# Projections of q and k one unit earlier, and v's projection and the value result's turns one unit later, in a two-layer attention kernel

## The chip, the core and the metric

The kernel runs on one core of a Trainium2 chip. The metric is device microseconds of one execution, lower is better. Each time below is of one core.

A core has a TensorE (PE, the matrix engine; PEld is its weight load), a VectorE (DVE), a ScalarE (ACT), a GpSimd (POOL) and a SyncE (SP), here used to issue DMAs. Each engine works through its own list of instructions in order; they meet by semaphores only. So an instruction that waits holds up everything behind it on its engine.

## What is computed

```
x = layernorm(x + attention(x))              # layer 1: causal, 16 batches of 256 tokens, D = 128, 16 heads of 8
h = layernorm(x; ln1)                        # layer 2
q, k, v = h@wq + bq, h@wk + bk, h@wv + bv
x = x + softmax(q k^T / sqrt(8)) v @ wo + bo # not causal
e = argmax(layernorm(x; ln2) @ gate_w + gate_b)     # one of 8 experts per token
x = layernorm(x + relu(hn2 @ w1[e] + b1[e]) @ w2[e] + b2[e])
```

In the first layer q, k and v have no bias and the output is `ctx @ Wo + bo`. The inner layernorm keeps scale and shift of its own (ln1, ln2).

## The kernel before

**Jobs and slots.** A job is the attention of one batch in one layer: jobs 0 to 15 are layer 1, jobs 16 to 31 layer 2. `run_slots` walks over slots n = -4 to 33. In slot n the engines work at once on several jobs: the exponentials and the value product of job n, the row maxima of job n+1 (and the first half of n+2), v's projection of n+1, the projections of q and k of job n+4, and the output projection, residual and layernorm of job n-1. In layer 2 also the gate's routing of n-2 and n-3.

**Halves and units.** Each slot has two halves hf (8 heads each), and each half has units u: 6 in the first layer, 8 in the second (`UNITS`). A unit is one bank of scores for the maxima (PE `max_matmul`, L484, with mask products L491 in layer 1; DVE `reduce_unit`, L949, reads it) and one bank of scores for the exponentials (PE `exp_matmul`, L522; ACT `exp_unit`, L784, reads it). There are two banks of each kind, so PE may begin unit u only when DVE has reduced and ACT has exponentiated unit u-2 (`max_wait`, `exp_wait`). In layer 1 POOL also masks each unit of the exponentials (`mask_unit`, L1278). Behind u = 5 and behind the next half's u = 1 PE multiplies the exponentials with v (`probs_v`, L553).

**Side work.** All other work is hung behind a unit by hand, with `if u == ... and hf == ...`, on each engine. For this change these chains matter:

- q and k of job n+4: PE turns the input (`turn_x`, L593), ACT copies it (`copy_xT`), PE projects q and then k (`score_qk`, L601), ACT rounds both to bf16 (`first_qk`, L821 in layer 1, L824 in layer 2), DVE takes the remainder (`rest_qk`, L958 and L962), ACT rounds that (`second_qk`, L832), POOL takes the third part (`third_qk`, L1303), SP stores them. Before, they stand in half 1 at u = 2 (turn), 2 (copy), 4 and 5 (projections), 5 (first), 6 (rest), 6 (second).
- The maxima: POOL splits them into three bf16 parts (`split_max`, L1291 to L1297), PE turns these (`turn_max`, L566, at u = `MAX_TURN`: 2 in layer 1, 3 in layer 2), ACT copies them (`copy_max`, L799).
- v of job n+1: `score_v` (L574, same bank ps_mv as `turn_max`, so it waits for `copy_max`), then DVE `copy_v` (L979, L981). Before, at `MAX_TURN` + 1 and + 2.
- The value result of job n-1, second half: ACT `copy_acc` (L840), PE `turn_o` (L611, at u = 2), DVE `invert_denominators` (L990) and `scale_o` (L999), PE `turn_oo` (L618), ACT `copy_ooT` (L846), PE `project` (L625), DVE `add_residual`, `y_statistics`, `y_mean_var` (L1015, L1024, L1031). `LATE_O` sets the units of those between.
- Layer 1 on POOL in half 1: `y_deviation` at u = 2, `add_bias` at u = 3, `deviation_of_normed` (L1328 to L1336) behind the mask of u = 5, and then the next slot's `split_max`. In layer 2 `make_rows` (L1356 to L1370) stands at u = 4 of half 1, ahead of that `split_max`.

A table entry such as `MAX_TURN[n < B]` takes the second number in layer 1 and the first in layer 2.

## Time and profile before

| | us |
|---|---|
| median of 3 runs | 701.51 (697.69 to 705.75) |
| the profiled execution | 696.18 |
| its span in the trace | 694.3 |
| mean granted clock | 0.959 of full speed |

| engine | busy us | share |
|---|---|---|
| PE | 574.8 | 83% |
| DVE | 485.5 | 70% |
| POOL | 436.1 | 63% |
| ACT | 413.8 | 60% |

The program has five stretches: start-up to 61 us, layer 1 to 240 us in slots of 14.88 us, the passage between the layers to 307 us, layer 2 in slots of 17.84 us to 506 us and 16 us after that, and then the last jobs and the experts from 598 us. Slot times are read from the distance of the same instruction in neighbouring slots. Engines that have idle time in a slot are named in the rows with what released them: "[0.99 <-DVE negmax L949]" is an idle time of 0.99 us that ended when that work ended. Where an instruction waited for two engines, the one that ended last by the trace is named, which need not be the one that it was waiting for.

### The profile page before, as it was taken

To read this page: it belongs to the slowest core of one execution; us is meant where nothing else is said; L and a number is where in the kernel's file an instruction comes from. 1 tells how busy PE (TensorE), PEld (TensorE's weight loads), DVE (VectorE), ACT (ScalarE), POOL (GpSimd) and SP (SyncE) were. 2 spreads that over 40 slices of the span, in tenths; PEclk is the share of its full clock that TensorE was granted. 3 is DMA by queue.
4 is the path that set the end of the run, shared out by engine and by line. 5 is a ranking of instruction groups with operands and counts; after the bars stand their busy time and mean duration, and the time that the engine had idled before them with its cause. 6 is when DMAs were issued, how large, how long until landed. Compare 5 with 4: busy or idle time off the path is not lost.

```text
span 694.3 us, 18832 instructions
## 1 busy us (share of the span) xinstructions
PE 574.8 (83%) x6008; PEld 339.3 (49%) x6009; DVE 485.5 (70%) x1368; ACT 413.8 (60%) x974; POOL 436.1 (63%) x958
## 2 busy tenths in 40 slices
PE   3699999998999999797888888888888883599992
PEld 1355555555555554343443343343433341599992
DVE  4355777777777776977788887887888825277672
ACT  2125666666666665666666666666676671377772
POOL 7025777777777886734565666666665575177774
PEclk9999999999999998989999999999999996699997
DMA  4635797465454453634344444444443001433320
GB/s 121 123 79 133 162 183 164 96 122 115 104 126 94 95 119 85 112 83 93 83 93 89 103 101 101 101 102 102 101 87 79 26 25 55 131 90 91 93 68 12
DMA packets 76627, 68.49 MB, mean 99 GB/s; under 512 B 10724, under 2 KB 67703, under 8 KB 76544
## 3 DMA queue, kind: packets, MB, share of 16 engines
q1 hardware_dynamic: 67632, 55.79, 37.8%
q10 hardware_dynamic: 5952, 4.73, 2.8%
q0 software_dynamic: 2960, 6.91, 2.7%
q8 instruction: 47, 0.77, 0.5%
q14 instruction: 36, 0.29, 0.2%
HBM read 44.36 MB, written 22.71 MB: 97 GB/s over the span
## 4 chain that ended last, share of the span: by engine, by line
PE 70%; DVE 11%; issue 7%; ACT 5%; POOL 4%; DMA 2%; SPq 1%; DVEq 0%; POOLq 0%
PE ps_acc L553 15%; PE ps_max L484 14%; DVE negmax L949 7%; PE ps_max L491 6%; PE ps_x L601 6%; PE ps_max L746 4%; PE ps_acc L611 3%; PE ps_mv L574 3%; PE ps_acc L625 3%; PE ps_acc L758 3%; PE ps_exp L522 2%; DVE rest L962 2%; PE ps_exp L746 2%; PE ps_acc L618 2%; PE ps_mv L758 2%
## 5 line engine op out<-in xcount | busy, mean ns | idle before, releaser
L949 DVE TENSOR_REDUCE negmax<-ps_max 128x2 f32<-128x512 f32 (+1 forms) x448 | 302.5, 683 | 125.1 <-PE ps_max L491 69.3
L784 ACT ACTIVATE probs<-ps_exp 128x512 f32<-128x512 f32 x448 | 258.7, 594 | 97.1 <-PE ps_exp L522 90.0
L484 PE MATMUL ps_max<-qk_ops 61*128 61x256 bf16 (+1 forms) x1024 | 176.9, 270 | 67.1 <-DVE negmax L949 39.9
L522 PE MATMUL ps_exp<-qk_ops 64*128 64x256 bf16 (+1 forms) x1024 | 168.0, 266 | 2.1 <-ACT probs L784 1.7
L484 PEld LDWEIGHTS ps_max<-qk_ops 61*128 61x128 bf16 x1024 | 64.3, 97 | 153.4 <-issue 79.0
L553 PE MATMUL ps_acc<-probs,v_aug 128*32 128x256 f32 (+1 forms) x2048 | 128.3, 369 | 0.2 <-ACT probs L784 0.2
L1278 POOL TENSOR_SCALAR_AFFINE_SELECT probs<-probs 128x256 f32<-128x256 f32 (+1 forms) x192 | 90.4, 482 | 51.7 <-ACT probs L784 50.7
L553 PEld LDWEIGHTS ps_acc<-probs,v_aug 128*32 128x32 f32 x2048 | 54.5, 111 | 53.3 <-issue 23.5
L491 PE MATMUL ps_max<-causal_g,shifted_b 64*128 64x256 bf16 (+2 forms) x384 | 80.1, 291 | 0.0
L522 PEld LDWEIGHTS ps_exp<-qk_ops 64*128 64x128 bf16 x1024 | 62.8, 95 | 7.0 <-ACT probs L784 5.4
L1291 POOL CAST m_parts<-negmax 128x16 bf16<-128x16 f32 x64 | 12.6, 196 | 79.5 <-DVE negmax L949 79.4
L1474 POOL DMA_INDIRECT out_dram<-zout,tokens x39 | 39.5, 1012 | 18.7 <-issue 13.1
L601 PE MATMUL ps_x<-xT,w_in 128*128 128x256 f32 x128 | 48.2, 464 | 0.9 <-ACT xT L809 0.9
L1378 POOL DMA_INDIRECT rows_dram<-rows,slot_u x32 | 33.1, 1036 | 22.2 <-DVE slot_u L1111 16.6
L491 PEld LDWEIGHTS ps_max<-causal_g,shifted_b 64*128 64x128 bf16 x384 | 36.8, 102 | 4.6
L1303 POOL TENSOR_TENSOR parts<-rest,parts 128x512 bf16<-128x512 f32 x32 | 37.0, 1156 | 2.9 <-ACT parts L832 2.9
L840 ACT ACTIVATE oT<-ps_acc 128x256 f32<-128x256 f32 x64 | 24.6, 384 | 21.1 <-PE ps_acc L553 21.1
L832 ACT ACTIVATE parts<-rest 128x512 bf16<-128x512 f32 x32 | 20.1, 629 | 23.7 <-DVE rest L958 13.6
L746 PE MATMUL ps_max<-tT,wt 128*128 128x128 f32 x208 | 30.3, 292 | 1.5 <-issue 1.1
L611 PE MATMUL ps_acc<-ident,oT 128*128 128x128 f32 x128 | 29.0, 310 | 2.7 <-ACT oT L840 2.7
L902 ACT ACTIVATE midT<-ps_max,wt 128x128 f32<-128x128 f32 x104 | 29.5, 367 | 2.7 <-PE ps_max L746 2.0
L601 PEld LDWEIGHTS ps_x<-xT,w_in 128*128 128x128 f32 x128 | 21.0, 204 | 20.1 <-issue 18.0
(144 smaller groups left out, 950.1 us busy)
## 6 DMA issues: line engine op xcount, KB each, us to landing
parts_dram<-parts SPq DMA_DIRECT2D x32, 384.0 KB, 3.4
qk_ops<-parts_dram SPq DMA_DIRECT2D x64, 192.0 KB
qk_ops<-parts_dram SPq DMA_DIRECT2D x64, 128.0 KB
trow<-rows_dram SPq DMA_DIRECT2D x39, 130.0 KB, 2.0
qk_ops<-parts_dram SPq DMA_DIRECT2D x64, 64.0 KB
x_dram<-yn SPq DMA_DIRECT2D x16, 129.0 KB, 6.1
xin<-x_dram SPq DMA_DIRECT2D x16, 129.0 KB, 2.4
xin<-in_L_attn_x_dram SPq DMA_DIRECT2D x16, 128.0 KB, 2.8
```

What stands on the lines that cost most here:

```text
L484: last = nc.tensor.matmul(bank[:, a * nk:(a + 1) * nk], q_ops[at:at + MAX_ROWS, r, h, blk * P:(blk + 1) * P], k_ops[at:at + MAX_ROWS, r, h ...
L491: last = nc.tensor.matmul(cols, shifted_b[at:at + ROWS_G, (1 - lo) * ROWS_G:(1 - lo) * ROWS_G + P], mask, start=False, stop=(a == n_parts ...
L522: last = nc.tensor.matmul(bank[:, w * nq:(w + 1) * nq], k_ops[at:end, r, h, kb * P:(kb + 1) * P], q_ops[at:end, r, h, q0:S], start=(w == 0 ...
L553: last = nc.tensor.matmul(ps_acc[hf][32 * w:32 * w + 32, q0:S], v_aug[:, p, kb, h, :], rhs, start=(g == 0), stop=(g == 3), skip_group_chec ...
L601: last = nc.tensor.matmul(ps_x[:, t * S:(t + 1) * S], w_in[:, layer_of(k), t], xT[:, k % AHEAD], start=True, stop=True, skip_group_check=True)
L611: last = nc.tensor.transpose(ps_acc[hf][:, blk * P:(blk + 1) * P], oT[:, hf, blk * P:(blk + 1) * P], ident[:])
L746: last = nc.tensor.matmul(bank[:, c * P:(c + 1) * P], wt[:, t % 3, c * P:(c + 1) * P], tT[:, t % 3], start=True, stop=True, skip_group_che ...
L784: nc.scalar.activation(probs[:, hf, u], ps_exp[u % 2][:], ACT.Exp, scale=SCALE).then_inc(exp_done, 1)
L949: nc.vector.tensor_reduce(dst, src, AX.X, ALU.max, negate=True).then_inc(max_reduced, 1)
L1278: nc.gpsimd.affine_select(out=v, in_=v, compare_op=ALU.is_ge, fill=zero_fill, base=0, pattern=pattern, channel_multiplier=-1).then_inc(mas ...
L1303: nc.gpsimd.tensor_tensor(parts[:, p, 2:4], rest[:], parts[:, p, 1:5:3], ALU.subtract).then_inc(qk_split, 1)
L1474: nc.gpsimd.indirect_dma_start(out=out_rows, out_offset=bass.IndirectOffsetOnAxis(ap=tokens[:, t % 6], axis=0), in_=zout[:, r], in_offset= ...
```

## The change

`turn_x` and `copy_xT` move from u = 2 to u = 1 in half 1, `score_qk` from u = 4, 5 to u = 3, 4, `first_qk` from 5 to 4 and `rest_qk` from 6 to 5, there ahead of layer 1's `normalise_y`. This holds in both layers. `second_qk` stays at u = 6. In the second layer, in half 0, `turn_o` moves from u = 2 to 3 (`O_TURN`), `score_v` from 4 to 5 and `copy_v` from 5 to 6 (`V_TURN`), and `LATE_O` from 5 to 6, which moves `invert_denominators`, `scale_o`, `turn_oo`, `copy_ooT` and `project` by one unit each. Nothing is added or removed.

```diff
-LATE_O = (5, 4)
+V_TURN = (5, 3)
+O_TURN = (3, 2)
+LATE_O = (6, 4)
@@ PE
-                    if u == 2 and hf == 1 and is_job(n + 4):
+                    if u == 1 and hf == 1 and is_job(n + 4):
                         turn_x(i, par, n)
...
-                    if u == 2 and hf == 0 and is_job(n - 1):
+                    if u == O_TURN[n <= B] and hf == 0 and is_job(n - 1):
                         turn_o(i, par, n, -1, 1)
-                    if u == MAX_TURN[n < B] + 1:
-                        if hf == 0 and is_job(n + 1):
-                            score_v(i, par, n)
+                    if u == V_TURN[n < B] and hf == 0 and is_job(n + 1):
+                        score_v(i, par, n)
...
-                    if u in (4, 5) and hf == 1 and is_job(n + 4):
-                        score_qk(i, par, n, u - 4)
+                    if u in (3, 4) and hf == 1 and is_job(n + 4):
+                        score_qk(i, par, n, u - 3)
@@ ACT
-                    if u == 2 and hf == 1 and is_job(n + 4):
-                        copy_xT(i, par, n)
...
+                        if hf == 1 and is_job(n + 4):
+                            copy_xT(i, par, n)
...
-                    if u == 5 and hf == 1 and is_job(n + 4):
+                    if u == 4 and hf == 1 and is_job(n + 4):
                         first_qk(i, par, n)
@@ DVE
-                        if u == MAX_TURN[n < B] + 2 and is_job(n + 1):
+                        if u == V_TURN[n < B] + 1 and is_job(n + 1):
                             copy_v(i, par, n)
...
+                        if u == 5 and is_job(n + 4):
+                            rest_qk(i, par, n)
                         if u == 5 and is_job(n - 1) and layer_of(n - 1) == 0:
                             normalise_y(i, par, n)
-                        if u == 6 and is_job(n + 4):
-                            rest_qk(i, par, n)
```

The order on VectorE in a slot of the second layer, half 1, from the reduction of unit 4 to the next slot's first two. Line numbers after the change are higher by one on this engine (by two on TensorE). Before:

```order
L949 TENSOR_REDUCE negmax<-ps_max 128x2
L990 RECIPROCAL rden<-ps_acc 128x16
L949 TENSOR_REDUCE negmax<-ps_max 128x2
L999 TENSOR_TENSOR o<-ps_acc,rden 128x2x64
L949 TENSOR_REDUCE negmax<-ps_max 128x2
L962 SCALAR_TENSOR_TENSOR rest<-ps_x,bqk,parts 128x256 x2
L949 TENSOR_REDUCE negmax<-ps_max 128x2 x2
L1100 TENSOR_TENSOR at<-ps_x,base 128x16
```

After the change, at the same place:

```order
L950 TENSOR_REDUCE negmax<-ps_max 128x2
L991 RECIPROCAL rden<-ps_acc 128x16
L950 TENSOR_REDUCE negmax<-ps_max 128x2
L1000 TENSOR_TENSOR o<-ps_acc,rden 128x2x64
L963 SCALAR_TENSOR_TENSOR rest<-ps_x,bqk,parts 128x256 x2
L950 TENSOR_REDUCE negmax<-ps_max 128x2 x3
L1101 TENSOR_TENSOR at<-ps_x,base 128x16
```

The remainder of q and k has passed the reduction of unit 6 and now stands right behind the scaling of o.

The order on TensorE in the same half, from `turn_o` on. Each unit of the second layer is two products of `max_matmul` and two of `exp_matmul`, and ps_x takes q's and then k's projection. Before:

```order
L611 MATMUL ps_acc0<-ident,oT 128x128 x2
L484 MATMUL ps_max0<-qk_ops 128x256
L522 MATMUL ps_exp0<-qk_ops 128x256
L484 MATMUL ps_max0<-qk_ops 128x256
L522 MATMUL ps_exp0<-qk_ops 128x256
L601 MATMUL ps_x<-xT,w_in 128x256
L484 MATMUL ps_max1<-qk_ops 128x256
L522 MATMUL ps_exp1<-qk_ops 128x256
L484 MATMUL ps_max1<-qk_ops 128x256
L522 MATMUL ps_exp1<-qk_ops 128x256
L553 MATMUL ps_acc1<-probs,v_aug 32x256 x8
L601 MATMUL ps_x<-xT,w_in 128x256
```

After the change:

```order
L613 MATMUL ps_acc0<-ident,oT 128x128 x2
L603 MATMUL ps_x<-xT,w_in 128x256
L486 MATMUL ps_max0<-qk_ops 128x256
L524 MATMUL ps_exp0<-qk_ops 128x256
L486 MATMUL ps_max0<-qk_ops 128x256
L524 MATMUL ps_exp0<-qk_ops 128x256
L603 MATMUL ps_x<-xT,w_in 128x256
L486 MATMUL ps_max1<-qk_ops 128x256
L524 MATMUL ps_exp1<-qk_ops 128x256
L486 MATMUL ps_max1<-qk_ops 128x256
L524 MATMUL ps_exp1<-qk_ops 128x256
L555 MATMUL ps_acc1<-probs,v_aug 32x256 x8
```

k's projection has passed unit 5 and the value product behind it, q's has passed unit 4.

The order on TensorE in half 0 of the second layer, behind the value product of unit 5. Before, with v's projection already done:

```order
L553 MATMUL ps_acc0<-probs,v_aug 32x256 x8
L618 MATMUL ps_acc1<-ident,o 128x128 x2
L484 MATMUL ps_max0<-qk_ops 128x256
L522 MATMUL ps_exp0<-qk_ops 128x256
L484 MATMUL ps_max0<-qk_ops 128x256
L522 MATMUL ps_exp0<-qk_ops 128x256
L625 MATMUL ps_acc1<-w_out,ooT 128x128 x2
L643 MATMUL ps_x<-gate_w_sb,hnT 128x8 x2
```

After the change:

```order
L576 MATMUL ps_mv<-w_in,xT 128x128 x2
L486 MATMUL ps_max0<-qk_ops 128x256
L524 MATMUL ps_exp0<-qk_ops 128x256
L486 MATMUL ps_max0<-qk_ops 128x256
L524 MATMUL ps_exp0<-qk_ops 128x256
L620 MATMUL ps_acc1<-ident,o 128x128 x2
L645 MATMUL ps_x<-gate_w_sb,hnT 128x8 x2
L486 MATMUL ps_max1<-qk_ops 128x256
L524 MATMUL ps_exp1<-qk_ops 128x256
L486 MATMUL ps_max1<-qk_ops 128x256
L524 MATMUL ps_exp1<-qk_ops 128x256
L627 MATMUL ps_acc1<-w_out,ooT 128x128 x2
```

v's projection now stands between the value product and unit 6, the turn of o behind unit 6, and between that turn and the output projection lie the gate and all of unit 7.

## Rows read from the trace of the kernel before

**Rows 1.** Windows, one slot each: span, busy per engine (count), granted clock, DMA share, GB/s

```profile
195.38:210.26 14.88, 13.89 (x176) 8.22 (x174) 11.08 (x30) 9.50 (x21) 11.11 (x28) 1.00 0.50 111
255.35:273.19 17.84, 16.42 (x171) 9.05 (x169) 11.38 (x31) 9.82 (x22) 12.37 (x30) 0.81 0.41 91
396.65:414.49 17.84, 14.66 (x163) 7.18 (x161) 14.70 (x42) 12.22 (x27) 11.69 (x23) 1.00 0.44 100
414.49:433.44 18.95, 15.96 (x162) 7.47 (x161) 14.87 (x42) 12.27 (x27) 11.69 (x23) 0.91 0.40 93
532.85:548.84 15.99, 13.06 (x155) 6.34 (x155) 13.32 (x40) 10.82 (x22) 9.37 (x21) 1.00 0.11 30
```

**Rows 2.** Timeline: start, duration, engine, instruction, [idle before]; a first-layer slot's end

```profile
198.05 0.23 PE L484 MATMUL ps_max<-qk_ops 61*128 61x128 bf16 x1
198.49 0.60 ACT L784 ACTIVATE probs<-ps_exp 128x512 f32<-128x512 f32 x1 [0.70 <-PE ps_exp L522]
198.82 0.99 POOL L1278 TENSOR_SCALAR_AFFINE_SELECT probs<-probs 128x256 f32<-128x256 f32 x2
199.49 0.70 PE L601 MATMUL ps_x<-xT,w_in 128*128 128x256 f32 x2
...
200.22 0.60 ACT L821 ACTIVATE parts<-ps_x 128x512 bf16<-128x512 f32 x1 [1.14 <-PE ps_x L601]
...
200.85 0.69 DVE L958 TENSOR_TENSOR rest<-ps_x,parts 128x512 f32<-128x512 f32 x1 [0.64 <-ACT parts L821]
...
201.58 0.63 ACT L832 ACTIVATE parts<-rest 128x512 bf16<-128x512 f32 x1 [0.76 <-DVE rest L958]
...
202.16 0.22 POOL L1297 TENSOR_TENSOR m_parts<-m_rest,m_parts 128x16 bf16<-128x16 f32 x1
...
202.84 0.27 PE L484 MATMUL ps_max<-qk_ops 61*128 61x256 bf16 x1 [0.99 <-DVE negmax L949]
...
203.31 0.24 PE L566 MATMUL ps_mv<-ident_b,m_parts 128*48 128x128 bf16 x1
```

**Rows 3.** Timeline at the end of a second-layer slot

```profile
400.19 0.70 PE L601 MATMUL ps_x<-xT,w_in 128*128 128x256 f32 x2
...
400.93 0.84 ACT L824 ACTIVATE parts<-ps_x,bqk 128x256 bf16<-128x256 f32 x2 [1.00 <-PE ps_x L601]
...
401.86 0.87 DVE L962 SCALAR_TENSOR_TENSOR rest<-ps_x,bqk,parts 128x256 f32<-128x256 f32 x2
...
402.39 0.27 PE L484 MATMUL ps_max<-qk_ops 61*128 61x256 bf16 x1 [0.96 <-ACT probs L784]
...
402.76 0.63 ACT L832 ACTIVATE parts<-rest 128x512 bf16<-128x512 f32 x1 [0.51 <-DVE rest L962]
...
404.01 0.27 PE L484 MATMUL ps_max<-qk_ops 61*128 61x256 bf16 x1 [0.91 <-DVE negmax L949]
```

**Rows 4.** Timeline, the following slot's half 0: TensorE's other waits

```profile
405.92 0.44 PE L611 MATMUL ps_acc<-ident,oT 128*128 128x128 f32 x2 [0.18 <-ACT oT L840]
407.55 0.49 PE L574 MATMUL ps_mv<-w_in,xT 128*128 128x128 f32 x2 [0.23 <-ACT m_rows L799]
412.84 0.27 PE L484 MATMUL ps_max<-qk_ops 61*128 61x256 bf16 x1 [0.59 <-DVE negmax L949]
```

**Rows 5.** Timeline of second-layer slots that have no q and k to project

```profile
532.25 0.24 PE L566 MATMUL ps_mv<-ident_b,m_parts 128*48 128x128 bf16 x1 [0.64 <-POOL m_parts L1297]
537.36 0.69 DVE L949 TENSOR_REDUCE negmax<-ps_max 128x2 f32<-128x512 f32 x1 [0.84 <-PE ps_max L484]
540.91 0.24 DVE L1031 BATCH_NORM_AGGREGATE mv_y<-st_y 128x2 f32<-128x6 f32 x2
548.24 0.24 PE L566 MATMUL ps_mv<-ident_b,m_parts 128*48 128x128 bf16 x1 [0.63 <-POOL m_parts L1297]
```

**Rows 6.** Timeline, half 0 of the second layer: VectorE's `at` beside GpSimd's third part

```profile
405.01 1.16 POOL L1303 TENSOR_TENSOR parts<-rest,parts 128x512 bf16<-128x512 f32 x1
405.04 1.16 DVE L1104 TENSOR_TENSOR at<-at,onehot_b 128x16 f32<-128x16 f32 x1
```

## The prediction

> **What bounds the kernel now.** I read the windows slot by slot first, then the timeline at the end of a slot in each layer, then the waits of TensorE inside a slot, and last the slots that have no q and k to project. The reader is to see that no engine is full and that TensorE is the one that most others wait for. In a slot of layer 1 it is busy 13.89 of 14.88 us, in one of layer 2 14.66 of 17.84 us; VectorE's 14.70 us stand beside that [rows 1].
>
> In layer 1 nearly all of the missing time is one hole at the slot's end. k's projection starts at 199.49, its rounding on ScalarE at 200.22, the remainder on VectorE at 200.85, the second rounding at 201.58, and only behind that may ScalarE exponentiate the next slot's unit 0, which TensorE needs for unit 2. It goes on at 202.84, after 0.99 us of idle [rows 2]. The trace names VectorE's reductions there; the first of them was over in time, and the exponential is what I take the wait to be for.
>
> In layer 2 the same chain leaves two holes. Unit 0 waits 0.96 us for the exponential of unit 6, which stood behind the first rounding. Unit 1 waits 0.91 us, by my reading for the exponential of unit 7, which stood behind the second rounding at 402.76 [rows 3]. Half 0 has three more: 0.18 us for the copy of the value result, 0.23 us for `copy_max` in front of v's projection, 0.59 us for a reduction that comes late after the output projection waited for its copy [rows 4]. Together these are 2.87 us of a slot of 17.84.
>
> Slots without q and k take 15.99 us [rows 1]. There TensorE waits 0.63 us at `turn_max` for the split maxima [rows 5], so a loop through GpSimd is closed: `turn_max`, TensorE's half 0, VectorE's residual and moments, GpSimd's deviation, bias, rows and split, `turn_max` again. Its pieces are 5.11 us from `turn_max` to the reduction of unit 7 (532.25 to 537.36), 3.55 us to the moments (540.91) and 7.33 us to the next `turn_max` (548.24) [rows 5].
>
> **The change, part one: q and k in layer 2** (12 slots, n = 16 to 27). Nothing is added, so each cost is a shift. k's projection begins where unit 5 and the value product stood, about 1.3 us earlier: its start goes from 400.19 to 398.87. Projection to rounding is 0.74 us (400.19 to 400.93) and the rounding 0.84 [rows 3], so it ends at 400.45. VectorE is by then just behind the reduction of unit 5 and the scaling of o, at about 400.75; the remainder of 0.87 us ends at 401.6, then follow the reductions of units 6 and 7. ScalarE has unit 6's exponential behind it at 401.8 (TensorE scores that unit at the same time as before, and an exponential takes 0.6 us), so the second rounding starts there, for 402.76 before [rows 3]. It, the exponential of unit 7 and TensorE's unit 1 follow each other as before, each about 0.93 us earlier: unit 1 at 403.08 in place of 404.01 [rows 3]. Unit 0 gains almost nothing (402.3 for 402.39), since the remainder now stands ahead of the reduction that it needs.
>
> **Part two: v and the value result in layer 2.** `turn_o` comes behind unit 3, when the copy is long done (0.18). v's projection comes behind the value product, when `copy_max` is long done (0.23). Between `turn_oo` and `project` now lie the gate and unit 7, where before unit 6 alone lay there, so the wait for the copy shrinks to nearly nothing. The reduction of unit 7 comes earlier by about as much. I take 0.95 of the 1.00 us in [rows 4]. Two things go the other way: `turn_o` (0.44 us on TensorE [rows 4]) now stands behind `turn_max` instead of ahead of it, and `copy_v`'s four small instructions, by my estimate 0.6 us, stand between the reductions of units 6 and 7. Both lie in the loop through GpSimd.
>
> Without that loop the slot would be 17.84 - 0.93 - 0.95 = 15.96 us, and a little under it where the reductions also come closer. With it: ahead of the reduction of unit 7 VectorE idled 0.84 us [rows 5]. TensorE scores that unit ahead of the output projection now, and `copy_v` fills 0.6 us of the idle time, so 0.2 us is what the loop can win: 15.99 - 0.2 = 15.8 us. The two limits nearly agree; I take **15.9 us, a gain of 1.95 us a slot**. The ends are 15.6 (both parts full) and 16.9 (only part one works).
>
> One term could spoil this. VectorE's `at` took 1.16 us, starting 0.03 us after GpSimd's third part began and ending as it ended [rows 6]. In the new order I find `at` at 404.1, while GpSimd's `make_rows` and split, which stay where they were, keeps the third part from starting before 405.0. So I count `at` as short. If it stayed at 1.16 us, unit 4 would wait about 0.5 us, 6 us in all. The Trainium skill, SBUF — State Buffer, section "SBUF: two separate sides", says that an instruction of VectorE with two inputs in SBUF and one of GpSimd exclude each other, and that whichever starts first keeps the ports. By that rule the order decides, as in my sum; a view of these 1.16 us as the operation's own cost would make the sum 6 us larger.
>
> **Part three: q and k in layer 1** (n = 0 to 11). TensorE's gate moves forward: the second rounding would start at about 200.97 instead of 201.58, so unit 2 at 202.23 instead of 202.84. But k's projection now stands ahead of unit 5, and its rounding ahead of the exponential of unit 5. The projection starts at 198.05, the rounding 0.73 us later at 198.78, and the exponential behind it at 199.31 instead of 198.49 [rows 2]. GpSimd masks that unit (the second of the pair that ends at 199.81) and then works through `deviation_of_normed` and `split_max` without a gap, to 202.38. The exponential now ends at 199.91, the mask (0.6 us) 0.81 us later than before, and all behind it moves too, to 203.19. `turn_max` stood at 203.31 [rows 2], and so could come at 203.24 at the earliest. What was slack of 0.93 us is used up, and the 0.61 us won at unit 2 are lost again at `turn_max`, one instruction group later. I take 0.05 us a slot, 0.6 us in all. The ends: 0.6 us a slot gained (7 us) if the mask is not held up, 0.25 us a slot lost (3 us) if GpSimd is later than I have it.
>
> **Part four, the rest.** The start-up slots have no gain: there too the reduction of unit 5 is later by as much as the projection is earlier. Slots 12 to 15 mix the layers: 0.25 us each for two, 0.5 us each for two. The interval into slot 16 has half of the new order: 1.5 us. Slots 28 to 31 gain 0.2 us each by the loop above, of which I count two. Copies, DMAs and SyncE: the parts of q and k are stored behind `load_max` as before and are needed a slot later, so they stay hidden; were they not, the maxima of half 1 would wait.
>
> **Sum**, against the profiled execution of 696.18 us: 11 full intervals x 1.95 = 21.5, and 1.5 + 0.6 + 0.5 + 1.0 + 0.4 = 4.0, so 25.5 us less: 670.7 us. That execution lies 5.3 us under the median of the three runs (701.51). Against the median the forecast is **676.0 us**.
>
> **Rivals.**
>
> - *Layer 1 gains in full* (the mask is not the bound): 7 us less, 669. For it: GpSimd's spans are rough. Against: its list there has no gap.
> - *The value turns bring nothing*, because the loop through GpSimd keeps their time and `turn_o` and `copy_v` have moved into it: layer 2 at about 16.9 us a slot, 11 us less gain, 687. For it: TensorE waits at `turn_max` already where there is no q and k [rows 5].
> - *No change to speak of.* The hole moves instead of closing: the remainder on VectorE now comes ahead of the reduction of unit 6, and unit 0 waits for that as long as it now waits at unit 1. That needs the remainder to end 1 us later than worked out. 695 to 705.
> - *Slower*, by the mask in layer 1. If GpSimd's chain reached `turn_max` not at 203.24 but d later, each of about 14 slots would lose d; it decides above d = 1.8 us, if layer 2 gains as said. The trace has nothing of that size. With layer 2 gaining only 0.3 us a slot, d = 0.5 us would do: 710.
> - *The clock.* TensorE fell to half speed several times in layer 2 after busy stretches: one slot of each three takes 18.95 us at a granted 0.91, for 17.84 [rows 1], and in the passage one took 17.84 at 0.81, for 14.88. If all of these went, 9 us more would be won: 667. The Trainium skill, TensorE: Matmul & The Clock Gate, section "What's actually happening", says that activity releases the throttle; by it fuller slots should have fewer such falls. Against it the rows of the slots: the full layer 1 slot runs at 1.00 and the next fuller one at 0.81 [rows 1]. If the falls became twice as many, 5 us would be lost: 681.
>
> **How the numbers follow.** Chances: forecast (670 to 682) 0.55; layer 1 in full or clock falls gone 0.15; value turns bring nothing, or more clock falls, 0.17; no change 0.07; slower 0.06. Leaving out the last two and the far end of the second, the range is 666 to 689 us. About 1% is what a measurement here can tell from no change. Faster by over 1% is under 694.5 us: the first three cases, 0.87. Within 1%: 0.07. Slower: 0.06.
>
> **What would show it.** Right: slots in layer 2 at 15.7 to 16.1 us, unit 1's wait after a slot's end down to about 0.5 us, `turn_max` of half 0 waiting shortly for GpSimd, `at` at 0.3 us. In layer 1 slots of 14.8 to 14.9 us, with the idle time moved from unit 2 to `turn_max`, and the exponential of unit 5 right behind the first rounding. Wrong: layer 1 slots under 14.5 or over 15.1 us, layer 2 slots over 16.5 us, `project` still waiting for its copy, or a granted clock under 0.93.

## The result, and the profile after

| | before | after |
|---|---|---|
| median of the runs, us | 700.86 (697.69 to 705.75) | 658.87 (657.55 to 660.3) |
| the profiled execution, us | 696.18 | 657.55 |
| its span in the trace, us | 694.3 | 655.7 |
| mean granted clock | 0.959 | 0.973 |

The time is 0.9395 of before, with an interval of 0.9334 to 0.9457: 42 us less where 25.5 were forecast. 658.87 lies under the forecast range (666 to 689). The page of the kernel after, its totals, the row of the granted clock in 40 slices, and the chain of work that ended last:

```profile
span 655.7 us, 18832 instructions
...
PE 557.8 (85%) x6008; PEld 336.2 (51%) x6009; DVE 477.4 (73%) x1368; ACT 415.6 (63%) x974; POOL 435.8 (66%) x958
...
PEclk9999999999999999899999999999999995799997
...
PE 57%; POOL 20%; DVE 8%; issue 7%; ACT 4%; DMA 2%; SPq 1%; POOLq 0%; DVEq 0%
```

TensorE is busy 557.8 us for 574.8 before, with the same number of instructions. Between the start-up and the experts one slice of the clock row lies under 9, for two before; a fall of some 3 us inside a slice of 16 does not show there. GpSimd has 20% of the chain, for 4% before.

The windows, one slot each, answer to [rows 1]: a slot of layer 1, one where the layers pass over, one of layer 2. The columns are span, busy us of each engine (count), granted clock, DMA share, GB/s.

```profile
184.37:198.89 14.52, 13.74 (x175) 8.18 (x175) 11.13 (x29) 9.59 (x21) 11.09 (x29) 1.00 0.52 112
272.42:289.51 17.09, 14.36 (x156) 7.47 (x154) 14.60 (x35) 10.53 (x22) 12.83 (x31) 0.93 0.53 99
384.52:400.38 15.86, 14.14 (x161) 7.13 (x161) 14.11 (x42) 12.34 (x27) 11.68 (x24) 1.00 0.49 108
```

Layer 1 went from 14.88 to 14.52 us a slot (forecast 14.83), layer 2 from 17.84 to 15.86 (forecast 15.9).

Measured from one slot's first `turn_max` to another's, so that each stretch holds the same work, the two profiled executions compare like this, in us:

| stretch | before | after | gain | forecast |
|---|---|---|---|---|
| start to slot 1 | 69.35 | 68.17 | 1.2 | 0 |
| slots 1 to 11 | 163.73 | 159.76 | 4.0 | 0.6 |
| slots 12 to 16 (passage) | 83.83 | 77.61 | 6.2 | 3.0 |
| slots 17 to 27 | 198.99 | 174.17 | 24.8 | 21.5 |
| slots 28 and 29 | 32.34 | 31.72 | 0.6 | 0.4 |
| the rest | 146.06 | 144.27 | 1.8 | 0 |
| sum | 694.3 | 655.7 | 38.6 | 25.5 |

The end of a layer 1 slot in the timeline of the kernel after answers to [rows 2]. The columns are start, duration, engine, instruction, [idle before it, and who ended it].

```profile
191.66 0.24 PE L568 MATMUL ps_mv<-ident_b,m_parts 128*48 128x128 bf16 x1
...
192.31 0.44 PE L613 MATMUL ps_acc<-ident,oT 128*128 128x128 f32 x2
...
192.59 0.60 PE L603 MATMUL ps_x<-xT,w_in 128*128 128x256 f32 x2
...
193.12 0.23 PE L486 MATMUL ps_max<-qk_ops 61*128 61x128 bf16 x1
...
193.77 0.70 PE L603 MATMUL ps_x<-xT,w_in 128*128 128x256 f32 x2
...
195.00 0.59 ACT L785 ACTIVATE probs<-ps_exp 128x512 f32<-128x512 f32 x1
...
195.11 1.18 POOL L1279 TENSOR_SCALAR_AFFINE_SELECT probs<-probs 128x256 f32<-128x256 f32 x2
...
196.68 0.63 ACT L833 ACTIVATE parts<-rest 128x512 bf16<-128x512 f32 x1 [1.09 <-DVE rest L959]
...
197.94 0.27 PE L486 MATMUL ps_max<-qk_ops 61*128 61x256 bf16 x1 [0.37 <-ACT probs L785]
...
198.62 0.22 POOL L1298 TENSOR_TENSOR m_parts<-m_rest,m_parts 128x16 bf16<-128x16 f32 x1
...
198.89 0.24 PE L568 MATMUL ps_mv<-ident_b,m_parts 128*48 128x128 bf16 x1 [0.41 <-POOL m_parts L1298]
```

The wait of 0.99 us at unit 2 is 0.37 now, and `turn_max` waits 0.41 us for GpSimd's split, where it did not wait before. That is the exchange that the prediction described. Its size was not: the slot came out 0.36 us shorter instead of 0.05.

The end of a layer 2 slot answers to [rows 3] and [rows 6]. 400.38 begins the next slot.

```profile
393.54 0.70 PE L603 MATMUL ps_x<-xT,w_in 128*128 128x256 f32 x2
...
397.00 0.27 PE L486 MATMUL ps_max<-qk_ops 61*128 61x256 bf16 x1 [0.86 <-DVE negmax L950]
...
397.70 0.27 PE L486 MATMUL ps_max<-qk_ops 61*128 61x256 bf16 x1
...
398.60 0.73 POOL L1371 TENSOR_TENSOR rows<-yg,ln_all 128x256 f32<-128x256 f32 x1
398.72 0.63 DVE L1105 TENSOR_TENSOR at<-at,onehot_b 128x16 f32<-128x16 f32 x1
...
400.38 0.24 PE L568 MATMUL ps_mv<-ident_b,m_parts 128*48 128x128 bf16 x1 [0.74 <-POOL m_parts L1298]
```

Unit 0 still waits 0.86 us, unit 1 (397.70) no longer waits (the prediction had it at about 0.5 us still), and `turn_max` waits 0.74 us for the split. In the whole slot these two waits of 0.86 and 0.74 us are the only ones of TensorE over 0.15 us; before there were five with 2.87 us.

### The profile page after: what moved, and what is told of

Same layout as the page of the kernel before. It is cut to its first block, busy times and chain, and to the rows that moved or that the text cites. A ratio compares the mean times of both kernels' runs of the same rounds, so it can differ in the third digit from the quotient of the medians.

```text
span 655.7 us, 18832 instructions
## 1 busy us (share of the span) xinstructions
PE 557.8 (85%) x6008; PEld 336.2 (51%) x6009; DVE 477.4 (73%) x1368; ACT 415.6 (63%) x974; POOL 435.8 (66%) x958
## 4 chain that ended last, share of the span: by engine, by line
PE 57%; POOL 20%; DVE 8%; issue 7%; ACT 4%; DMA 2%; SPq 1%; POOLq 0%; DVEq 0%
PE ps_max L486 11%; PE ps_acc L555 8%; PE ps_max L493 5%; PE ps_max L747 4%; PE ps_x L603 3%; DVE negmax L950 3%; PE ps_mv L576 3%; PE ps_acc L759 3%; PE ps_acc L627 3%; POOL yn_rows L1363 3%; PE ps_acc L613 3%; PE ps_exp L747 2%; PE ps_exp L524 2%; PE ps_mv L759 2%; PE ps_acc L620 2%
## 5 line engine op out<-in xcount | busy, mean ns | idle before, releaser
L785 ACT ACTIVATE probs<-ps_exp 128x512 f32<-128x512 f32 x448 | 256.3, 594 | 100.0 <-PE ps_exp L524 95.1
L486 PE MATMUL ps_max<-qk_ops 61*128 61x256 bf16 (+1 forms) x1024 | 170.3, 267 | 40.3 <-DVE negmax L950 16.9
L524 PE MATMUL ps_exp<-qk_ops 64*128 64x256 bf16 (+1 forms) x1024 | 162.4, 263 | 0.9 <-ACT probs L785 0.6
L486 PEld LDWEIGHTS ps_max<-qk_ops 61*128 61x128 bf16 x1024 | 62.6, 96 | 124.0 <-issue 61.1
L555 PE MATMUL ps_acc<-probs,v_aug 128*32 128x256 f32 (+1 forms) x2048 | 124.5, 360 | 0.2 <-ACT probs L785 0.2
L603 PE MATMUL ps_x<-xT,w_in 128*128 128x256 f32 x128 | 45.3, 442 | 0.9 <-ACT xT L810 0.9
L1320 POOL TENSOR_SCALAR ve_y<-mv_y 128x2 f32<-128x2 f32 x32 | 7.4, 232 | 37.0 <-DVE mv_y L1032 37.0
L1210 DVE COPY wt<-w_all 128x644 f32 x39 | 19.8, 509 | 15.0 <-issue 8.9
```

Of the source, the lines that this page charges most:

```text
L486: last = nc.tensor.matmul(bank[:, a * nk:(a + 1) * nk], q_ops[at:at + MAX_ROWS, r, h, blk * P:(blk + 1) * P], k_ops[at:at + MAX_ROWS, r, h ...
L524: last = nc.tensor.matmul(bank[:, w * nq:(w + 1) * nq], k_ops[at:end, r, h, kb * P:(kb + 1) * P], q_ops[at:end, r, h, q0:S], start=(w == 0 ...
L555: last = nc.tensor.matmul(ps_acc[hf][32 * w:32 * w + 32, q0:S], v_aug[:, p, kb, h, :], rhs, start=(g == 0), stop=(g == 3), skip_group_chec ...
L603: last = nc.tensor.matmul(ps_x[:, t * S:(t + 1) * S], w_in[:, layer_of(k), t], xT[:, k % AHEAD], start=True, stop=True, skip_group_check=True)
L785: nc.scalar.activation(probs[:, hf, u], ps_exp[u % 2][:], ACT.Exp, scale=SCALE).then_inc(exp_done, 1)
```

## The experiments

Each table or row below that speaks of a slot measures it from `turn_max` to `turn_max`. Every kernel here computes everything. Each ratio is to runs of the kernel before made beside it, whose medians lie between 697.2 and 699.9 us (700.86 in the table above), so times in us of different experiments can differ by that much for no other reason.

### q and k alone

The kernel after with the value turns and v's projection put back:

```diff
-V_TURN = (5, 3)
-O_TURN = (3, 2)
-LATE_O = (6, 4)
+V_TURN = (4, 3)
+O_TURN = (2, 2)
+LATE_O = (5, 4)
```

> The changed kernel with the tables of v and of the value result put back (V_TURN (4, 3), O_TURN (2, 2), LATE_O (5, 4)); only q and k are moved. Theory one (the two parts act apart in layer 2, as my sum had it): slots of layer 1 stay at 14.52 us, those of layer 2 come to 17.84 - 0.93 = about 16.9 us, so about 12 us more than the changed kernel, 671 us, and up to 9 us more if TensorE's clock falls come back. Rival (the loop through GpSimd alone sets layer 2, the value turns brought nothing): slots of layer 2 at 15.9 us, 659 us.

Measured: 668.95 us (668.43 to 670.64), a ratio of 0.9588 [0.9543, 0.9633]. Windows of one slot in each layer:

```profile
184.16:198.68 14.52, 13.74 (x175) 8.19 (x175) 11.14 (x29) 9.59 (x21) 11.09 (x29) 1.00 0.54 116
389.88:406.40 16.52, 14.24 (x163) 7.17 (x161) 14.13 (x41) 12.22 (x26) 11.70 (x24) 1.00 0.49 109
```

Layer 1 comes from this part alone, as it must. In layer 2 the part is worth 17.84 - 16.52 = 1.32 us a slot where I had 0.93. The waits at units 0 and 1 fell from 1.87 us [rows 3] to 0.98 (0.83 and 0.15), so 0.89 us, as worked out. (The waits of half 0 are 0.18, 0.38 and 0.59 us; of these the 0.38 for `copy_max` was 0.23, and the time from `turn_max` to the next unit is shorter by the same 0.15.) The other 0.43 us are TensorE's own time. I had counted a shift only, and no saving there. `turn_o` and q's projection, now side by side, take 0.81 us to the next unit, for 0.40 and 0.63 apart: 0.22. `turn_x`, now right behind the value product, no longer parts two units, which take 0.54 us together for 0.33 and 0.32: 0.11. The last 0.1 us lies in units 6 and 7.

### v and the value result alone

The kernel after with the q and k steps one unit back, as before (`turn_x` and `copy_xT` at unit 2, `score_qk` at 4 and 5, `first_qk` at 5, `rest_qk` at 6):

```diff
-                    if u in (3, 4) and hf == 1 and is_job(n + 4):
-                        score_qk(i, par, n, u - 3)
+                    if u in (4, 5) and hf == 1 and is_job(n + 4):
+                        score_qk(i, par, n, u - 4)
```

> The kernel before with only v's projection and the value result's turns moved by one unit in layer 2. Theory one: layer 1 at 14.88 us a slot as before, layer 2 at 17.84 - 0.95 = about 16.9 us, so about 689 us, with fewer falls of TensorE's clock than before if these depend on how full the slots are. Rival (the holes at the slot's end are the whole gain): slots of layer 2 at 17.8 us, 700 us.

Measured: 685.77 us (680.48 to 687.58), 0.9811 [0.9743, 0.9878]. Layer 2 slots take 17.13 us, 0.71 less. The window of one slot, and all waits of TensorE in it:

```profile
400.96:418.09 17.13, 14.52 (x162) 7.21 (x160) 14.59 (x42) 12.31 (x27) 11.68 (x24) 1.00 0.50 105
```

```profile
402.00 0.28 PE L486 MATMUL ps_max<-qk_ops 61*128 61x256 bf16 x1 [0.43 <-ACT probs L785]
...
410.12 0.28 PE L486 MATMUL ps_max<-qk_ops 61*128 61x256 bf16 x1 [0.22 <-DVE negmax L950]
...
414.61 0.27 PE L486 MATMUL ps_max<-qk_ops 61*128 61x256 bf16 x1 [0.97 <-ACT probs L785]
...
416.23 0.27 PE L486 MATMUL ps_max<-qk_ops 61*128 61x256 bf16 x1 [0.91 <-DVE negmax L950]
```

The three waits of [rows 4] (0.18, 0.23, 0.59) are all gone, and two of 0.43 and 0.22 us stand at unit 4 of the two halves: behind `turn_max` and `turn_o` TensorE comes to it sooner, and in half 0 finds the exponential not ready. The waits of units 0 and 1 are untouched, 0.97 and 0.91 us. The two parts alone gain 1.32 + 0.71 = 2.03 us, together 1.98. So the parts add up almost exactly, though each was sized wrongly, by 0.39 too little and by 0.24 too much.

### `turn_o` ahead of `turn_max`

```diff
-O_TURN = (3, 2)
+O_TURN = (2, 2)
```

> The changed kernel with turn_o back at unit 2 in layer 2, ahead of turn_max, v and the rest as changed. Theory one (turn_o stands in the loop through GpSimd, behind the wait at turn_max): the slot of layer 2 loses its 0.37 us, 15.86 to about 15.5 us, 16 slots, 654 us. Rival (the copy of the value result comes late for unit 2, and TensorE's own list is as long as the loop): no change, 659 us.

Measured: 654.57 us (653.44 to 655.26), 0.9377 [0.9334, 0.9419].

```profile
384.25:399.75 15.50, 14.32 (x160) 7.04 (x160) 14.12 (x41) 12.22 (x26) 11.69 (x24) 1.00 0.52 112
```

```profile
398.97 0.44 PE L613 MATMUL ps_acc<-ident,oT 128*128 128x128 f32 x2 [0.18 <-ACT oT L841]
...
399.48 0.22 POOL L1298 TENSOR_TENSOR m_parts<-m_rest,m_parts 128x16 bf16<-128x16 f32 x1
...
399.75 0.24 PE L568 MATMUL ps_mv<-ident_b,m_parts 128*48 128x128 bf16 x1
```

The slot is 0.36 us shorter, which is `turn_o`'s time to the next unit. The step rests on this: the interval of its ratio overlaps that of the kernel after. The turn now fills the wait for the split, and the wait of 0.18 us for its copy is hidden in it. So the loop through GpSimd is the bound of layer 2 after the change, and `turn_o` behind `turn_max` lies in it, as the prediction's part two says.

### GpSimd's deviation behind the split

`deviation_of_normed` has four small instructions, 196.26 to 197.83 in the kernel after. They stand between the masks and the split. Here they come one half later, behind the split (with the job index and the waits moved along):

```diff
+                        if hf == 0 and is_job(n - 2) and layer_of(n - 2) == 0:
+                            deviation_of_normed(i, par, n)
...
-                    if u == 5 and hf == 1 and is_job(n - 1) and layer_of(n - 1) == 0:
-                        deviation_of_normed(i, par, n)
```

> The changed kernel with GpSimd's deviation_of_normed of layer 1 moved from behind the mask of unit 5 to behind the split of the maxima of the next slot's half 0. Theory one (GpSimd's list from that mask to the split holds turn_max and so the slot of layer 1): turn_max no longer waits 0.41 us, slots go from 14.52 to about 14.1 us, 12 to 14 slots, 653 us. Rival (unit 2 is held by ScalarE's exponential, and turn_max's wait only takes the slack behind it): slots at 14.5 us, 659 us. A worse rival: the store of layer 1's result is held back and the maxima's parts stand behind it on SyncE: over 660 us.

Measured: 651.71 us (651.06 to 654.47), 0.9343 [0.9295, 0.9391], and 14.07 us a slot in layer 1.

```profile
191.60 1.17 POOL L1279 TENSOR_SCALAR_AFFINE_SELECT probs<-probs 128x256 f32<-128x256 f32 x2
...
193.56 0.22 POOL L1298 TENSOR_TENSOR m_parts<-m_rest,m_parts 128x16 bf16<-128x16 f32 x1
...
194.42 0.27 PE L486 MATMUL ps_max<-qk_ops 61*128 61x256 bf16 x1 [0.37 <-ACT probs L785]
...
194.89 0.24 PE L568 MATMUL ps_mv<-ident_b,m_parts 128*48 128x128 bf16 x1
```

The split is done at 193.78, a microsecond ahead of `turn_max`, which no longer waits. The 0.45 us gained are that wait (0.41) and little else. This shows that GpSimd's list of mask, deviation and split held the layer 1 slot after the change. Here too the slots tell it (14.07 for 14.52), as the intervals of the ratios overlap. With both of the last two edits:

> Both single steps together, on the changed kernel: deviation_of_normed behind the split in layer 1, turn_o at unit 2 in layer 2. They act in different layers, so they should add: 658.9 - 7.2 - 4.3 = 647.4 us, slots of 14.07 and 15.50 us. Rival (what one frees the other already freed): 651 us.

Measured: 648.57 us (648.42 to 651.21), 0.9288 [0.9228, 0.9349], slots of 14.08 and 15.50 us. GpSimd has 4% of the chain again:

```profile
PE 67%; DVE 13%; issue 8%; ACT 4%; POOL 4%; DMA 2%; SPq 1%; DVEq 0%; ACTq 0%; POOLq 0%
```

### What layer 1 gained: the turn next to the projection

In the kernel after, `turn_o` (192.31) and q's projection (192.59) stand next to each other and take 0.81 us to the start of unit 4 (193.12). Before, apart, they took 0.37 us (from 196.40) and 0.63 us (from 197.42 to 198.05, [rows 2]):

```profile
196.40 0.44 PE L611 MATMUL ps_acc<-ident,oT 128*128 128x128 f32 x2
196.77 0.23 PE L484 MATMUL ps_max<-qk_ops 61*128 61x128 bf16 x1
...
197.42 0.70 PE L601 MATMUL ps_x<-xT,w_in 128*128 128x256 f32 x2
```

If this saving of 0.19 us is what brought the mask forward, parting them must take it back. In this kernel the turn stands behind unit 2 in layer 1:

```diff
-                    if u == 3:
+                    if u == (2 if n < B else 3):
                         if hf == 1 and is_job(n):
                             turn_o(i, par, n, 0, 0)
```

> The kernel after, with one edit for layer 1: the first value result of a slot is turned behind unit 2 (next to the split maxima) and no longer behind unit 3, directly ahead of q's projection. Everything is computed. In the kernel after, unit 3's turn and q's projection stand next to each other and take 0.81 us from the start of the turn to unit 4 (192.31 to 193.12); apart, in the kernel before, they took 0.37 + 0.63 = 1.00. Theory (the 0.36 us that layer 1 gained per slot come from this 0.2 us, by which k's projection, the exponential of unit 5, its mask and the split end earlier than I had them): k's projection 0.2 us later after turn_max of half 1 (+2.3 for +2.11), the exponential of unit 5 at +3.5 for +3.34, layer 1 slots at 14.70 us. Rival (the gain comes from elsewhere, as from a shorter GpSimd list): slots stay at 14.52. Layer 2 stays at 15.86. Whole profile 2 us over the kernel after by the theory, 0 by the rival.

Measured: 663.3 us in one run (profile after: 657.55), layer 1 slots of 14.73 us, layer 2 slots of 15.87. The timeline at the end of such a slot:

```profile
194.47 0.24 PE L568 MATMUL ps_mv<-ident_b,m_parts 128*48 128x128 bf16 x1
...
195.49 0.70 PE L603 MATMUL ps_x<-xT,w_in 128*128 128x256 f32 x2
...
196.77 0.70 PE L603 MATMUL ps_x<-xT,w_in 128*128 128x256 f32 x2
...
198.00 0.59 ACT L785 ACTIVATE probs<-ps_exp 128x512 f32<-128x512 f32 x1
...
201.90 0.24 PE L568 MATMUL ps_mv<-ident_b,m_parts 128*48 128x128 bf16 x1 [0.42 <-POOL m_parts L1298]
```

From `turn_max` of half 1 to k's projection it is 2.30 us for 2.11 after, to the exponential of unit 5 it is 3.53 for 3.34, to the next `turn_max` 7.43 for 7.23. The same 0.2 us runs through every step to the slot's time. It is not all that was missed: the slot with the two apart, 14.73 us, is still 0.10 shorter than the 14.83 forecast. Only 2.6 of this kernel's 5.7 us in the span lie in layer 1; 3.3 lie in the passage, where the falls of the clock differ (its slot 15 took 20.20 us here at a granted 0.75, 17.09 at 0.93 in the kernel after).

The other way round, the kernel before with `turn_o` moved from unit 3 to unit 4, directly ahead of q's projection:

```diff
-                    if u == 3:
+                    if u == 4:
                         if hf == 1 and is_job(n):
                             turn_o(i, par, n, 0, 0)
```

> The kernel before, with one edit for both layers: the first value result of a slot is turned behind unit 4, directly ahead of q's projection, and no longer behind unit 3. Everything is computed. Theory (fp32 products next to each other on TensorE cost 0.2 us less, and q's and k's chain ends the slot's wait): layer 1 slots 14.88 - 0.2 = 14.7 us; layer 2 slots 17.84 - 0.2 = 17.65, which would be half of what the move of q and k alone gained over my 0.93 us (1.32). Rival (adjacency is worth nothing by itself; what counted was the move): 14.88 and 17.84. A loss is possible where the later turn holds up VectorE's reciprocal ahead of the reduction of unit 5: up to 0.3 us a slot.

Measured: 698.71 us in one run. Layer 1 slots are 14.77 us, a gain of 0.11 of the 0.2 expected; layer 2 slots are 18.01, a loss of 0.17.

```profile
195.38 0.44 PE L611 MATMUL ps_acc<-ident,oT 128*128 128x128 f32 x2
...
195.65 0.60 PE L601 MATMUL ps_x<-xT,w_in 128*128 128x256 f32 x2
...
397.28 0.28 PE L484 MATMUL ps_max<-qk_ops 61*128 61x256 bf16 x1 [0.33 <-DVE negmax L949]
```

The two stand 0.27 us apart, as in the kernel after (0.28), and take 0.80 us to unit 5, so standing side by side gives its time here too. What takes it back is unit 4, which TensorE now reaches sooner, with the reduction of unit 2 not done. In layer 2 it waits 0.33 us for it (397.28), and unit 4 begins 0.89 us behind unit 3, exactly as before with the turn between them. So the turn had cost nothing where it stood; behind unit 4 it does, and from unit 4 to unit 5 it is 1.13 us for 0.96. That 0.17 is the whole loss. In layer 1 the hole ahead of unit 4 is only 0.08 us (194.65 to 194.73), which leaves 0.11 of the 0.2. The reciprocal, which the expectation feared for, did not hold VectorE up: it has no idle time before it in either layer.

### The clock

I had read the falls of TensorE's clock as following busy stretches. The kernel before falls to half speed three times in slots 17 to 27, at 368, 423 and 477 us, for some 3 us each time, in a slot of about 18.95 us in place of 17.84. To tell "too busy" from "too many holes", the next kernel is the one before with 12 small bf16 products added ahead of unit 0 and 12 ahead of unit 1 of half 0, in slots 17 on, whose result nobody reads:

```diff
+                    if hf == 0 and u in (0, 1) and n > B:
+                        for _r in range(12):
+                            nc.tensor.matmul(ps_mv[:, 2 * P:3 * P], ident_b[:], shifted_b[:, 0:P], start=True, stop=True,
+                                             skip_group_check=True)
```

> The kernel before with 12 small bf16 products (128x128) added on TensorE ahead of unit 0 and 12 ahead of unit 1 in half 0 of slots 17 on, where it idles 0.96 and 0.91 us; they write columns of ps_mv that nobody reads. Nothing of the slot's length should change (17.84 us). Theory one (holes let the clock fall): the slots of 18.95 us go, the granted clock rises from 0.956 to 0.965 or more, 690 to 696 us. Rival (TensorE's clock falls after it has been full, or at fixed times): slots of 18.9 us stay or come more often, clock at 0.956 or lower, 697 us or more.

Measured: 695.9 us (694.13 to 698.39), 0.9959 [0.9927, 0.9991]. Slots 17 to 27 in one window each, first before, then filled:

```profile
316.91:515.90 198.99, 164.20 (x1752) 79.06 (x1750) 160.51 (x440) 134.38 (x285) 123.41 (x248) 0.97 0.43 95
```

```profile
315.44:511.07 195.63, 176.08 (x2016) 92.28 (x2015) 154.48 (x441) 134.24 (x285) 123.98 (x248) 1.00 0.44 97
...
386.20:404.03 17.83, 16.05 (x186) 8.45 (x185) 13.88 (x41) 12.22 (x26) 11.75 (x23) 1.00 0.44 99
```

TensorE does 12 us more work and the stretch is 3.4 us shorter: from slot 18 on every slot takes 17.84 us, and the clock is 1.00 throughout. Less idle time, fewer falls. The Trainium skill, TensorE: Matmul & The Clock Gate, section "What's actually happening", has it so (activity releases the throttle), and its section "A second HAM failure mode: psum-queue depth-cycling" tells of micro-idles between groups of products that bring the falls; this trace agrees, with waits of 0.2 to 0.96 us in the slots that fell. The median is 4 us lower. Between the two profiled executions only 0.9 us is left of the 3.4, since the products run on behind slot 27 and cost there (16.38 us for 15.99 in slot 29), and the rest behind slot 29 is 3.5 us longer, which was not followed.

The longest holes alone do not decide. With the value turns alone moved, the waits of 0.97 and 0.91 us stand as before, and slots 18 to 27 all run at 1.00 (slot 17 at 0.90). There the waits sum to 2.53 us in 17.13, where the kernel before has 2.87 in 17.84.

The stretch of slots 17 to 27 in the other kernels:

| kernel | us | granted clock |
|---|---|---|
| before, a second execution | 200.90 | 0.96 |
| before, q and k in layer 1 only | 201.23 | 0.96 |
| before, turn next to q | 201.77 | 0.97 |
| v and value turns moved | 188.60 | 0.99 |
| q and k moved | 181.16 | 1.00 |
| after | 174.17 | 1.00 |

The second execution was of the kernel before unchanged:

> The kernel before, unchanged, for a second trace. If its falls of the clock in layer 2 belong to it, a slot in three is 18.9 us long again and the clock is near 0.956; if they were chance, they are gone or elsewhere.

It took 696.2 us, and fell again, in five of the eleven slots (19, 22, 23, 24 and 27, for 19, 22 and 25). The falls belong to this kernel; their places do not.

And q and k moved in layer 1 only (n < 12), all else as before:

```diff
-                    if u in (4, 5) and hf == 1 and is_job(n + 4):
-                        score_qk(i, par, n, u - 4)
+                    if u in ((3, 4) if n < 12 else (4, 5)) and hf == 1 and is_job(n + 4):
+                        score_qk(i, par, n, u - (3 if n < 12 else 4))
```

> The kernel before with q and k moved in slots up to 11 only, which work at layer 1. If the gain of layer 1 stands by itself, its slots are 14.52 us and all else as before: 12 to 13 slots x 0.36 = 4.5 us less than the kernel before, about 693 us, with the slots of layer 2 at 17.84 us. Rival (the shorter slots of layer 1 are paid back in later falls of the clock): 697 us.

Measured: 697.94 us (690.95 to 701.64), 0.9973 [0.9923, 1.0022]. The layer 1 slots are at 14.53 us in the trace, so slots 1 to 11 are 3.8 us shorter. The time doesn't show it. In the profiled execution the passage and layer 2 are 3.5 us longer than in the profile of before, with five falls in slots 17 to 27. That is what the rival of the expectation had, shorter slots paid back in later falls, and its 697 us is nearer to the median than the theory's 693. The granted clock over all runs points the same way, but weakly: 0.941 to 0.958 here, 0.940 to 0.963 for the kernel before. Whether such a payback is a rule or the luck of these executions stays open. A gain of 4 us is as large as what the falls alone vary by from one execution of such a kernel to the next.

### A version that goes further

The kernel with both edits (648.57), and k's projection directly behind q's at unit 3:

```diff
-                    if u in (3, 4) and hf == 1 and is_job(n + 4):
-                        score_qk(i, par, n, u - 3)
+                    if u == 3 and hf == 1 and is_job(n + 4):
+                        score_qk(i, par, n, 0)
+                        score_qk(i, par, n, 1)
```

> The kernel after with the value result turned behind unit 2 in both layers, deviation_of_normed behind the split, and in addition k's projection directly behind q's at unit 3 (ScalarE's first rounding stays behind the exponential of unit 4). Everything is computed. Theory (adjacent fp32 products save another 0.17 us of TensorE and the rounding no longer waits 0.36 us for k's projection, but unit 4 comes 0.45 us later and its exponential with it): layer 1 slots 14.07 - 0.1 = 13.95, layer 2 slots 15.50 - 0.1 = 15.4, 646.5 us. Rival (unit 4's delay passes on through its exponential and the rounding to unit 5's, and the second rounding gains nothing): 14.2 and 15.6, 651 us.

Measured: 646.08 us (645.33 to 646.73), 0.9246 [0.9181, 0.9311].

```profile
179.72:193.64 13.92, 13.40 (x176) 8.35 (x174) 10.92 (x28) 9.36 (x21) 11.10 (x29) 1.00 0.61 119
377.49:393.00 15.51, 14.27 (x162) 7.13 (x160) 14.05 (x41) 12.20 (x26) 11.72 (x24) 1.00 0.48 112
```

```profile
187.69 0.44 PE L613 MATMUL ps_acc<-ident,oT 128*128 128x128 f32 x2
...
187.97 1.03 PE L603 MATMUL ps_x<-xT,w_in 128*128 128x256 f32 x4
```

In layer 1 the four products of both projections take 1.03 us for 0.60 and 0.70, and the slot is 0.15 us shorter. Layer 2 stays at 15.50: there units 0 and 1 wait 0.36 and 0.69 us where one unit waited 0.85, so what TensorE saves turns into waiting. The forecast for it was right in layer 1 and in the whole, and missed 0.1 us a slot in layer 2. It is the fastest of all, some 10 us under the kernel after by the ratios (0.9246 for 0.9395). Its interval overlaps that of the kernel before it, so that it beats that one rests on the slots, not on the ratio.

## Why the prediction was wrong, and where it was right

The sign, the order of the parts and the layer 2 rate came as worked out. The size did not: 25.5 us forecast, 38.6 between the profiled executions, 42.0 between the medians. Point by point:

- **The rate of layer 2: right, with luck in its terms.** "I take **15.9 us, a gain of 1.95 us a slot**": 15.86, and `turn_max` waits 0.74 us for the split, so the loop through GpSimd caps the slot as described [rows 5]. The 11 slots gave 21.5 us of this kind (195.63 us without falls, less 174.17), as forecast. The rival by which the value turns bring nothing is out: q and k alone stop at 16.52.
- **The two parts under that cap: sizes off, sum right by luck.** "Each about 0.93 us earlier" was right for the waits (0.89), but the slot gained 1.32, because TensorE's own time, put at no change, fell by 0.43. "I take 0.95 of the 1.00 us" gave 0.71: unit 4 of the two halves took over 0.65 us of waits, so these fell by 0.34 only, and the other 0.37 is TensorE's own time with other neighbours, not followed further. One error is +0.39 and one -0.24, so they cancel in the main; that the two together gave 2.03 us for the 1.88 worked out is luck, not a sign that the parts were understood.
- **`at`: right that it would not stay at 1.16, not that it would be short.** It took 0.63 us, from 398.72 to 399.35, beside GpSimd's instruction of 398.60 to 399.33. It ended with the GpSimd instruction that had begun just ahead of it, as in [rows 6]. The rule of the Trainium skill, SBUF — State Buffer, section "SBUF: two separate sides", that the prediction cites has it so, and this trace agrees: 1.16 us before and 0.63 after, each ending within 0.03 us of GpSimd's. No wait of TensorE over 0.15 us followed from it here.
- **Layer 1: this step failed.** The place was right, the term was mis-sized. "The exponential behind it at 199.31 instead of 198.49" (of unit 5) is a delay of 0.82 us; it was 0.59 (3.34 us behind `turn_max` of half 1, for 2.75). The split's end moved by 0.54 us and not by 0.81. I had k's projection start where unit 5 had stood, at 2.31 us behind `turn_max`. It started at 2.11, since q's projection had come next to `turn_o` and the pair took 0.81 us and not 1.00. The kernel with the two apart gives the 0.2 back at every step: exponential 0.78 us later, split 0.74, slot 14.73. So of the 0.31 us by which the slot beat the forecast (14.52 for 14.83) 0.21 is this pair, 0.07 lies elsewhere in the chain to the split, and 0.03 in half 0. In a chain whose two ends were to meet within 0.07 us, such terms are most of the gain: 0.36 us a slot and not 0.05. That is the whole miss of 3.4 us in slots 1 to 11, 2.3 of it by the pair.
- **The clock: this step failed in its reasoning.** "TensorE fell to half speed several times in layer 2 after busy stretches" drew a cause from two slots, the full one of layer 1 at 1.00 and the next at 0.81 [rows 1], and the sum put the falls at no change. The filled kernel shows the opposite. The three falls of slots 17 to 27 went away, at 1.1 us each 3.3 us. The rival by which all of these went took 9 us for it, and does not show from what; the runs show those 3.3 us, and at most the 3.2 us over forecast in the passage, where one fall stayed. I had given the rival a part of 0.15 and put its rule aside for the two rows.
- **The passage** was forecast at 3.0 us and gave 6.2. Before, three of its slots held falls (17.50, 16.76, 18.94 us); after, one, over the end of slot 14 and slot 15 (14.76 and 17.09 us, at 0.97 and 0.93). The layer 1 share is in it too. But this stretch varies by 3.4 us between kernels that are nearly the same (77.5 to 80.9 us in those with the whole change), so I don't split it further.
- **Start and end** were forecast at nothing and gave 1.2 and 1.8 us. The 1.2 us of the start are not shown to come from the change: the kernels with q and k moved have 67.4 to 69.9 us to slot 1, those without 68.5 to 69.4. The 1.8 us of the end were not tracked down; a second execution of before had 145.30 for 146.06, and q and k alone 145.17, so part of it is how executions differ.
- **From profile to median** I added 5.3 us, the distance of the profiled execution of before to its median. The kernel after lies only 1.3 us from its own. The kernel that falls less varied less: 657.55 to 660.3 for 697.69 to 705.75; the filled kernel too (694.13 to 698.39 over ten runs). Of the 17.1 us between forecast and median this is 4.0; the other 13.1 are those of the table.
- **The range** failed for one reason above the sizes: its lower end took each favourable rival alone (layer 1 in full, or the falls gone). Both came, the first by more than half (0.36 of 0.6 us a slot), the second in layer 2. Together at their full sizes they give 676 - 7 - 9 = 660, and the median, 658.87, lies under even that by what the distance from profile to median shrank.

The wait that the trace named at unit 2, VectorE's reductions, was the exponential, as the prediction took it: the reduction of unit 0 had ended 0.7 us earlier, the exponential (202.11, 0.60 us) only just, and the kernel after names `probs` there [0.37 <-ACT probs L785].

## What to carry to other kernels

When a wait is closed, follow the chain that comes next to within 0.1 us before writing "the gain is lost again": where two chains end within 0.1 us of each other, a term of 0.2 us decides most of the gain, and a moved instruction's cost depends on its new neighbours. Here the next chain was GpSimd's: taking four small instructions out of it gave 0.45 us a slot in layer 1, and putting a turn into the wait for it 0.36 in layer 2, each as much as layer 1 had gained by the change.

Holes of up to 1 us can have a second price on TensorE: in the kernel before, three of eleven slots, and five in another execution, held a fall of the clock (1.1 us each in the first trace) on top of the holes' own length. Where a change closes some of them, count this too; where two favourable effects can come together, let the range hold both at once.

## What the runs showed of the hardware

- Some fp32 products are cheaper side by side than with bf16 products between them. A pair of 128x128 turns and a 128x256 projection took 0.81 us together and 0.37 + 0.63 us apart; q's and k's projection together took 1.03 us to their end, for 0.60 and 0.70 us apart. It is no rule for all: behind the value product, fp32 too, k's projection still took 0.63 us in the kernel before (400.19 to 400.82).
- Useless work can shorten a stretch: 12 us of added products in 11 slots, and 195.63 us for 198.99.
- The clock fell to half though no wait of TensorE in the slot was over 0.96 us (a slot's waits come to 2.87). It did not fall in slots 18 to 27 where these were filled (1.56 us left) or closed (2.13 and less), nor where 0.97 and 0.91 stayed and the others were made smaller (2.53 in all). With its instructions and data unchanged, the kernel before fell partly in other slots the second time.
